# Values made once in the first stage, nine projections a step, and a new order of the last two tiles

## What was changed

The values of all tokens and all eight key-value heads are made in the first stage, as 32 tiles of 12 matmuls each, with tokens on the partitions, and are stored in DRAM. A step of attention loads its values (256 KB) instead of projecting and turning them: the value unit, its four transposes and ScalarE's two copies are gone, and nine units are left, in a new order. The PSUM banks go round in threes. The rows of decay of chunks 2 and 3 are asked for together, ahead of the store of results that stood before the second. The low parts of one half of the weights of queries and gates move from DVE to POOL. In the first stage PE no longer waits for the small vectors before its first transpose. In the output stage the products of the last tile with Wo all come before the experts of the last tile but one, and the last two tiles are worked on interleaved. The diff, cut to its core:

```diff
-UNITS = 10
+UNITS = 9
...
+            def store_v(v):
+                half, i = v // NT, v % NT
+                sp.wait_ge(v_set, v + 1)
+                sp.dma_start(v_dram[half * HG:(half + 1) * HG, i].rearrange("g s d -> s g d"),
+                             v_place(v).rearrange("p (g d) -> p g d", g=HG)).then_inc(v_count(v), 16)
...
+            sp.wait_ge(wv_lo, 2)
+            for i in (1, 2):
+                sp.dma_start(part(w_raw, i), half_piece(io["wv_t"], 1, i)).then_inc(wv_in[1], 16)
+            for v in range(8):
+                store_v(v)
...
-                    if i == 11:
-                        dve.wait_ge(trig_in, 32)
-                        rotate_tile(0)
+                    if i == V_LAG:
+                        for h in (1, 2):
+                            dve.wait_ge(w_hi, h)
+                            dve.tensor_tensor(dst(wv[0][1], h), part(w_raw, h), dst(wv[0][0], h).bitcast(F32),
+                                              ALU.subtract).then_inc(wv_lo, 1)
...
-            pe.wait_ge(small_in, 16 * (1 + 2 * B))
...
+            def values(v):
+                half, i = v // NT, v % NT
+                if i == 0:
+                    if half:
+                        pe.wait_ge(w_lo, 2)
+                    else:
+                        pe.wait_ge(wv_lo, 2)
+                pe.wait_ge(lo_set, i + 1)
+                if v >= 2:
+                    pe.wait_ge(v_set, v - 1)
+                wide(pe, pv[v % 2][:, :], [(x_parts(keep, i // NC, kt, slice(i % NC * P, (i % NC + 1) * P)),
+                                            (wv[half][0][:, kt, :], wv[half][1][:, kt, :])) for kt in range(KT)]).then_inc(v_done, 1)
+
+            def project_tile(r):
+                if r == 0:
+                    pe.wait_ge(w_lo, 3)
+                    pe.wait_ge(lo_set, NC)
+                if r == 1:
+                    pe.wait_ge(w_lo, 5)
+                if r >= 2:
+                    pe.wait_ge(rope_terms, r - 1)
+                project(pe, keep, *((wq, (r - 1) * D) if r else (wk, 0)), 0, p_proj[r % 2]).then_inc(unit_done, 1)
 
             for i in range(NT):
                 turn(i)
                 if i:
                     dt_rows(i - 1)
-                if i == 9:
-                    pe.wait_ge(w_lo, 1)
-                    pe.wait_ge(lo_set, NC)
-                    project(pe, keep, wkv, 0, 0, p_proj[0]).then_inc(unit_done, 1)
-                if i == 12:
-                    project(pe, keep, wkv, D, 0, p_proj[1]).then_inc(unit_done, 1)
+                if i >= V_LAG:
+                    values(i - V_LAG)
             dt_rows(NT - 1)
-            pe.wait_ge(w_lo, 3)
-            for h in range(HG):
-                project_q(h)
+            for v in range(NT - V_LAG, NT + TABLES_AT):
+                values(v)
             for k in (T_BIAS, T_W):
                 turn_table(k)
+            for r in range(ROPED):
+                project_tile(r)
+                values(NT + TABLES_AT + r)
+            for v in range(NT + TABLES_AT + ROPED, 2 * NT):
+                values(v)
...
+                if ahead(n):
+                    if has_last(n):
+                        sp.wait_ge(y_done, NC * n)
+                    else:
+                        sp.wait_ge(keep["v_out"], 16 * 2)
+                    load_v(g + (b + 1) // B, (b + 1) % B)
                 for c in range(NC):
-                    m = NC * n + c
-                    if more(n, c, 2):
-                        sp.wait_ge(decay_set, m + 1)
-                        nb, ncc = b + (c + 2) // NC, (c + 2) % NC
-                        load_g(g + nb // B, nb % B, ncc)
+
+                    for cc in ((0,), (1,), (2, 3), ())[c]:
+                        if more(n, cc, 2):
+                            sp.wait_ge(decay_set, NC * n + cc + 1)
+                            nb, ncc = b + (cc + 2) // NC, (cc + 2) % NC
+                            load_g(g + nb // B, nb % B, ncc)
                     if c == 0:
                         wait_ge(sp, qs_set, 3 * n)
...
-        K_UNIT, V_UNIT, Q_UNIT, GATE_UNIT = 0, 9, (2, 4, 6, 7), (1, 3, 5, 8)
+        K_UNIT, Q_UNIT, GATE_UNIT = 0, (1, 3, 5, 6), (2, 4, 7, 8)
         LAST = B * KVH - 1
 
-
-        BANKS = (0, 1, 2, 1, 0, 2, 1, 0, 2, 1)
+        BANKS = (0, 1, 2, 0, 1, 2, 0, 1, 2)
         LAST_BANKS = (0, 1, 0, 1)
...
-            def v_turn(n):
-                pe.wait_ge(v_set, n + 1)
-                pe.wait_ge(tok_saved, 2 * n + 1)
-                for c in range(NC):
-                    t = pe.transpose(p_tok[:, c, :], v_t[:, c * C:(c + 1) * C], ident[:, :])
                 t.then_inc(tok_done, 1)
 
...
                 scores(n, 0)
                 next_unit(g, b, n, K_UNIT)
                 chunk_state(n, 0)
+                next_unit(g, b, n, Q_UNIT[0])
                 gates(g, b, n, 0)
-                mix(n, 0)
-                for c in (1, 2):
-                    scores(n, c)
-                    next_unit(g, b, n, Q_UNIT[c - 1])
-                    chunk_state(n, c)
-                    gates(g, b, n, c)
-                    mix(n, c)
+                mix(g, b, n, 0)
+                scores(n, 1)
+                next_unit(g, b, n, Q_UNIT[1])
+                chunk_state(n, 1)
+                gates(g, b, n, 1)
+                mix(g, b, n, 1)
+                scores(n, 2)
                 next_unit(g, b, n, Q_UNIT[2])
+                chunk_state(n, 2)
+                next_unit(g, b, n, Q_UNIT[3])
+                mix(g, b, n, 2)
                 scores(n, 3)
-                next_unit(g, b, n, Q_UNIT[3])
+                gates(g, b, n, 2)
                 gates(g, b, n, 3)
                 k_turn(n + 1, b + 1)
-                next_unit(g, b, n, V_UNIT)
-                mix(n, 3)
-                v_turn(n + 1)
+                mix(g, b, n, 3)
 
...
-            def save_v_rows(n, b):
-                act.wait_ge(unit_done, unit(n, V_UNIT) + 1)
-                act.wait_ge(tok_done, 2 * n + 2)
-                act.activation(v_t[:, :], bank(n, b, V_UNIT)[:, :, :].rearrange("p h t -> p (h t)"), ACT.Copy).then_inc(v_set, 1)
-
...
-            def save_v(n):
-                act.wait_ge(tok_done, 2 * n + 2)
-                wait_ge(act, xw_set, 3 * n)
-                wait_ge(act, y_done, NC * n)
-                act.activation(v_tok[:, :, :], p_tok[:, :, :], ACT.Copy).then_inc(tok_saved, 1)
...
+            def w_low(w, high, g, done):
+
+                pool.wait_ge(high, 2 * g)
+                pool.tensor_tensor(dst(w[1], 2), part(w_raw, 2), dst(w[0], 2).bitcast(F32), ALU.subtract).then_inc(done, 1)
...
+            def last_two():
+                i, s = NT - 2, (NT - 2) % 2
+                wo_piece(i + 1, 1 - s, 0)
+                turn_x(i)
+                for j in range(1, NP):
+                    wo_piece(i + 1, 1 - s, j)
+                experts(i)
+                turn_x(i + 1)
+                dense(i)
+                turn_hw(i)
+                combine(i)
+                experts(i + 1)
+                dense(i + 1)
+                turn_hw(i + 1)
+                combine(i + 1)
 
```

More of the change, by code:

```diff
@@ L172, in x_part, with v_place, v_count @@
             return shared[:, b * KT:(b + 1) * KT, e, c * P:(c + 1) * P]
+        TABLES = 4
+        V_LAG, TABLES_AT = 3, 9
+        def v_place(v):
+            if v >= 2 * NT - 2:
+                return (keep["k"][:, 1, :], v_tok[:, 1, :, :].rearrange("p c d -> p (c d)"))[v - (2 * NT - 2)]
+            return xin[:, v, :] if v < NT - 2 else v_rows[v % 4]
+        early_out, place_out = sem("n_early_out"), [sem(f"n_place_out{i}") for i in range(4)]
+        def v_count(v):
+            return early_out if v < NT - 2 else place_out[v % 4] if v < 2 * NT - 2 else v_out
         @block.sync
@@ L201, in _ @@
             sp.dma_start(e_dram.rearrange("c b g h t -> (b g h) c t"), eg[:, :].rearrange("h (c t) -> h c t", t=C)).then_inc(g_out, 16)
+            for v in range(NT + TABLES, 2 * NT):
+                store_v(v)
             sp.wait_ge(g_out, 32)
+            for i in range(4):
+                sp.wait_ge(place_out[i], 16 * NT // 4)
         @block.gpsimd
@@ L221, in _ @@
                 pool.tensor_tensor(rstd[:, c0:c1], var[:, c0:c1], mhalf[:, c0:c1], ALU.pow).then_inc(rstd_set, 1)
[L222 to L225, removed]
-            add_rope(pool, keep, 0, 0, 0)
[L227 to L231, removed]
+            w_low(2, wv[1], 1)
+            w_low(3, wv[1], 2)
+            w_low(4, wk, 0)
+            w_low(5, wq, 1)
+            w_low(6, wq, 2)
+            add_rope(pool, keep, 0, 0, 0)
+            w_low(7, wg, 1)
+            w_low(8, wg, 2)
+            for r in range(1, ROPED):
                 add_rope(pool, keep, 0, 0, r)
@@ L363, in _ @@
             act.activation(eg[:, :], G[:, :], ACT.Exp).then_inc(eg_set, 1)
+            for v in range(NT + 4, NT + TABLES_AT):
+                save_v(v)
+            w_high(wg, 1, g_in, 32)
+            w_high(wg, 2, g_in, 32)
             for j, k in enumerate((T_BIAS, T_W)):
```

(132 more changed lines are left out.)

351 lines of the change are left out of this document (183 added, 168 removed).

## The computation

```python
x = hidden_states                                  # (4, 512, 512) f32
def attn(x):                                       # of layernorm(x)
    q = rope(x @ Wq.T)      # 32 heads x 128
    k = rope(x @ Wk.T)      # 8 heads x 128, each shared by 4 heads of q
    v = x @ Wv.T            # 8 heads x 128, no rope
    dt = softplus(x @ Win.T + dt_bias); g = -dt * exp(A_log_bias)
    # per chunk of 128 tokens, G = cumsum(g)
    y = (q k^T * exp(G_i - G_j) causal) @ (v * dt) + (q * exp(G)) @ state
    state = state * exp(G_last) + (k * exp(G_last - G))^T @ (v * dt)
    y = y / rms(y) * gnorm_w * silu(x @ Wg.T)
    return y @ Wo.T
x = x + attn(layernorm(x))
x = x + ffn(layernorm(x))    # x W^T + b, and softmax-weighted experts of rank 16
```

## The kernel as it stood

| | before |
|---|---|
| median of 3 runs | 1896.69 us (1889.1 to 1899.47) |
| profiled execution | 1899.84 us, span 1898.1 us |
| PE busy (matmul) | 1823.5 us, 96% |
| DVE busy | 1271.2 us, 67% |
| ACT busy | 692.1 us, 36% |
| POOL busy | 644.5 us, 34% |
| chain that ended last | PE 75%, DMA 7%, DVE 5%, issue 4%, ACT 2%, POOL 2% |

### Its profile

One profiled execution on the slowest core, in us unless ns is written; L12 is line 12 of the kernel. 1 busy time (PEld: TensorE's weight loads), 2 busy tenths in 40 slices (PEclk: granted clock), 3 DMA queues, 4 the chain that ended last, 5 costly groups with the idle time before them and its releaser, 6 DMA issues.

```text
span 1898.1 us, 27791 instructions
## 1 busy us (share of the span) xinstructions
PE 1823.5 (96%) x8856; PEld 1479.9 (78%) x8856; DVE 1271.2 (67%) x2340; ACT 692.1 (36%) x2186; POOL 644.5 (34%) x741
## 2 busy tenths in 40 slices
PE   6799999999999999999999999999979999999997
PEld 5578878787887787788787878888757888888885
DVE  7777877787787778778777867887765333333332
ACT  4533443443344444334444433443443211212111
POOL 3444444443444434444444434444411011010110
PEclk9899999999999999999999999999989999999998
DMA  4132332233233223323322232322455232322321
GB/s 157 46 106 76 97 100 62 66 96 106 70 101 103 62 63 100 106 72 99 103 63 70 95 102 69 100 72 66 145 193 167 68 100 82 96 86 80 100 80 32
DMA packets 111073, 173.54 MB, mean 91 GB/s; under 512 B 8016, under 2 KB 45904, under 8 KB 110928
## 3 DMA queue, kind: packets, MB, share of 16 engines
q1 hardware_dynamic: 110928, 171.80, 31.0%
HBM read 133.50 MB, written 38.27 MB: 90 GB/s over the span
## 4 chain that ended last, share of the span: by engine, by line
PE 75%; DMA 7%; DVE 5%; issue 4%; SPq 2%; ACT 2%; POOL 2%; ACTq 0%; DVEq 0%; POOLq 0%
PE p_proj L84 25%; PE p_kept L84 10%; PE p_tok L1236 9%; PE p_kept L1236 9%; DMA g_row<-g_scratch 6%; PE p_y L705 4%; PE p_score L84 4%; PE p_cst L690 4%; PE p_y L704 3%; PE p_qa L84 3%; PE p_f L1402 2%; SPq L609 2%; POOL q L113 1%; PE p_tok L673 1%; DVE z L848 1%
## 5 line engine op out<-in xcount | busy, mean ns | idle before, releaser
L113 POOL TENSOR_TENSOR q<-rope_a,rope_b 128x512 f32<-128x512 f32 x128 | 166.5, 1301 | 348.7 <-DVE rope_b L105 213.8
L84 PE MATMUL p_proj<-shared,wq_hi 128*128 128x512 f32 x744 | 251.9, 399 | 0.0
L84 PE MATMUL p_proj<-wg_hi,shared 128*128 128x512 f32 x528 | 189.8, 440 | 0.0
L942 ACT ACTIVATE probs<-g_row,stab 128x128 f32<-128x128 f32 x512 | 163.9, 402 | 57.9 <-POOL g_row L1064 57.9
L705 PE MATMUL p_y<-v_tok,probs 128*128 128x128 f32 x1024 | 182.2, 275 | 0.0
L84 PE MATMUL p_proj<-shared,wkv_hi 128*128 128x512 f32 x496 | 172.8, 410 | 0.0
L84 PE MATMUL p_kept<-wg_hi,shared 128*128 128x512 f32 x496 | 168.1, 420 | 0.0
L967 ACT ACTIVATE square<-p_y 128x128 f32<-128x128 f32 x512 | 134.2, 279 | 87.5 <-PE p_y L705 81.6
L84 PEld LDWEIGHTS p_proj<-shared,wq_hi 128*128 128x128 f32 x744 | 139.9, 188 | 32.3
L848 DVE SCALAR_TENSOR_TENSOR z<-p_y,srstd,gate 128x128 f32<-128x128 f32 x512 | 143.5, 341 | 27.7 <-issue 20.4
L705 PEld LDWEIGHTS p_y<-v_tok,probs 128*128 128x128 f32 x1024 | 150.1, 192 | 2.9
(11 more groups left out here) (198 smaller groups left out, 4204.9 us busy)
## 6 DMA issues: line engine op xcount, KB each, us to landing
g_row<-g_scratch SPq DMA_DIRECT2D x128, 256.0 KB, 6.0
z_scratch<-z_st SPq DMA_DIRECT2D x256, 128.0 KB
w_raw<-z_scratch SPq DMA_DIRECT2D x62, 512.0 KB, 6.6
e_row<-e_scratch SPq DMA_DIRECT2D x96, 256.0 KB, 4.0
w_raw<-in_wq_t SPq DMA_DIRECT2D x16, 512.0 KB, 8.2
w_raw<-in_wg_t SPq DMA_DIRECT2D x16, 512.0 KB, 5.7
w_raw<-in_wo_t SPq DMA_DIRECT2D x12, 512.0 KB, 6.0
w_raw<-in_wkv_t SPq DMA_DIRECT2D x8, 512.0 KB, 5.1
```

The costliest lines, as they stand in the source:

```text
L84: mm = pe.matmul(out, lhs[a], rhs[e], start=(i == 0 and j == 0), stop=(i == len(pairs) - 1 and j == 2))
L113: pool.tensor_tensor(out, keep["rope_a"][:, s, :], keep["rope_b"][:, s, :], ALU.add).then_inc(keep["roped"], 1)
L942: e = act.activation(probs[:, c % 2, h, :], g_row[:, c % 2, h, :], ACT.Exp, bias=stab[:, b % 2, c, T_BIAS, h:h + 1])
```

## Measured

Change in run time: -3.3%.

The kernel after takes 1833.43 us (median of 4 runs, 1832.61 to 1835.63) against 1897.1 us before (median of 4, 1889.1 to 1899.47): a ratio of 0.9673, 95% interval 0.9644 to 0.9703, so 63.7 us less. The profiled span is 1832.2 us against 1898.1 us.

A forecast was written before the change was run, and what follows sets the result against it. PE was taken to bound the kernel wherever the change acts. Gains of about 40 us (transposes and wait), 14 us (first stage) and 4 us (last tiles) sum to 58 us, less 8 us for new waits: 1847 us, range 1825 to 1873 us.

The forecast's parts named there:

- Transposes and the wait ahead of them: Attention steps: four value transposes cost 0.65 us a step, 21 us, plus 19.3 us waiting for ScalarE's copy; about 40 us gained.
- a danger that would be held off: Attention chain: the row of decay that took 7.03 us to land is asked for earlier, which should hold off the DMA wait.
- Eight us taken off for new waits: Shorter attention step: DVE's share rises from 79% to 87%, with small waits of PE on it; 8 us off the gain.
- The first stage: Value projections moved to the start, 87 us, fill PE's idle time there; 14 of 26 us taken as gained.
- The last two tiles: Last slice of the page: busy 7 tenths, 14 of 47 us idle; interleaving gives some 4 us.
- The strongest way to the other side: Attention: DVE's order or POOL's extra halves add 2 us waits in 31 steps, first stage fills nothing; about 1912 us; slower 0.04.

## Review

### Why the prediction was right, and where a step of it was not

The forecast was 1847 us in a range of 1825 to 1873 us, and the kernel takes 1833.4 us. The direction and the size held; the reason given for the largest term was wrong in half of it, and that term came near its size by luck.

**The main cause.** PE is the bound, and the gain is time in which PE turned values, waited, or ran at low clock. By the profiles, of the 65.9 us by which the span shrank some 32 us are waits and low clock in the steps of attention, 13 us the transposes, 12 us the first stage and 8 us the last two tiles. The largest of them came from the order of one DMA queue. With only the rows of decay asked for ahead of the stores (and of the loads of weights that follow them in every fourth step), the kernel before took 1870.4 us instead of 1894.3 us, and the time that its 31 steps spent over their best fell from 35 to 8 us.

**Transposes and the wait ahead of them: 40 us forecast, 45.8 us found, for another reason.** The prediction charged the transposes 0.65 us a step, 21 us in all, and took PE's 19.3 us of waiting there (18.5 us for the value copy by the row) for the cost of ScalarE's copy. What was found is 13.3 us of transposes and 32 us of waits and low clock: the first part was too high and the second too low, and the sum hid it. With the turn and the second copy left out of the kernel before, the kernel was only 11.0 us faster: the best step fell from 40.33 to 39.91 us, 0.43 us rather than 0.65, and PE then waited 19.4 us for the next step's split query. The copy was only the last link. Ahead of it, the queue issued a row of decay behind four stores, and in the six step ends that hold 15.3 of PE's 16.3 us of waits between 160 and 1330 us behind two loads of weights as well. GpSimd waited for the row, in order, and the rotated query and all that follows it were late. With the rows early, the new output stage and no turn together in the kernel before, the steps were 9.3 us over their best in sum, against 41.9 us with the turn alone left out. The prediction did name the row in the chain, as a danger that would be held off; it did not see that it was the cause of the waits which it had credited to the turn.

**Eight us taken off for new waits: none came.** VectorE's share rose to 86%, as forecast (87%), and 30 of the 31 steps take 37.09 to 37.10 us, which is 40.33 - 2.80 - 0.43 us. (A step counts from its first score to the next step's.) A busy share of 86% on another engine cost nothing here.

**The first stage: 14 us forecast, 12.1 us found.** The stretch from 60 to 80 us, in which PE had been busy 8.8 us, is full, and the first score comes 74.7 us later for 86.8 us of work moved in. PE stood 26.7 us ahead of the first score before and 16.2 us after; 2.2 us of this is the start, where PE's first transpose came at 11.55 us and now comes at 9.40 us. Another 2.1 us is clock: while PE was busy there before, it had 1.2 GHz for some 4 us.

**The last two tiles: 4 us forecast, 7.9 us found,** and 8.5 us when the new output stage was tried alone.

**The strongest way to the other side** was said to be VectorE's order or GpSimd's extra work leaving PE waiting in the shorter step. That danger was real, but it hung on the rows: with the rows asked for late in the new kernel it took 1948.7 us, 54 us more than the kernel before measured beside it. The same order of the queue that costs 24 us in the old kernel costs 115 us in the new one. Of these, 63 us went when GpSimd's wait for the row was moved behind the small operations on which VectorE's result hangs (1885.8 us), where the kernel before has it: the change had put the wait ahead of them. In the other 52 us the work moved to GpSimd has a part: with the wait moved, 12.6 of PE's 36.2 us of waiting come right behind GpSimd's low part of the query weights. With early rows the steps run at their best all the same. So the earlier rows are no extra of this change; without them it is a loss. The 1912 us that the prediction gave for this way does not come out of its terms: 1896.7 us, less 40 and 4 us, plus 31 waits of 2 us, is 1915 us.

**The clock.** The mean granted clock rose from 0.985 to 0.994 of full. Counted as time at 2.4 GHz, the low clock (1.2 GHz) took 28.8 us of the span before and 10.9 us after. Of these 10.1 and 6.6 us fall where PE stood idle anyway, so (28.8 - 10.1) - (10.9 - 6.6) = 14 us of the gain is clock, and it is part of the figures above. With late rows in the new kernel the mean was 0.969; PE waited 3.96 us in one step there, and the clock was at 1.2 GHz for 6.8 us from within that wait on, where twelve products that take 2.80 us at 2.4 GHz took 4.40 us. The Trainium skill, TensorE: Matmul & The Clock Gate, section What's actually happening, tells of these two levels, half rate when idle and full when busy, and the trace agrees.

**How one queue stops an engine elsewhere.** The stores wait in the queue's issuing engine for VectorE's turned result, and a row whose place is already free stands behind them; four stores then take 2.86 us to issue. In the kernel before, the row for the second chunk went out 9.2 us after its place was free, on average over the steps; asked for ahead of the stores it went out 0.15 us after. The Trainium skill, DMA: Bandwidth & Descriptors, section Anatomy of one DMA — SWDGE (gpsimd) path, puts it so: "DMA engines do not wait on semaphores", the issuing sequencer does, ahead of the dispatch. The trace agrees with these 9.2 us, in which the row was not issued at all. In the new kernel with late rows GpSimd in turn stood 6.85 us on one row while the small operations behind it had their input. The Trainium skill, PSUM — Partial Sum Buffer, section Engine vs sequencer instructions, calls the queues of ScalarE, VectorE and GpSimd strict FIFO; the 63 us that moving this wait gave back bear it out.

**Left open.** How much of the small waits that went last (6.2 us between the old kernel with early rows, the new output stage and no turn, which took 1851.3 us, and the kernel after) belongs to the new order of units, to VectorE's relief from half of the weights, or to the missing value copy was not tried apart. Nor were the parts of the 12 us in the first stage, the shares of the stores and of the loads of weights in the lateness of the rows, and the shares of the late row and of GpSimd's moved work in the 52 us.

### What to carry to other kernels

A wait is named by its last link: before you count it as the cost of the operation next to it, follow it to the DMA or store at its head, and test by removing the operation alone. In a queue that issues in order, put loads on which the next step depends ahead of stores that wait for this step's results, and on an in-order engine put a wait for a DMA behind short work that others need. When a step is reordered and made shorter, look again at each latency that fitted into the old one: the same late row cost 24 us in the old step of 40 us and 115 us in the new one of 37 us, and 63 us of that hung on where GpSimd waits for it.

### What had not been expected of the hardware

Four transposes of 128x128 f32 whose durations are 0.27 us each lengthen a step by 0.43 us, 0.11 us each. The chain showed them as 0.65 us, from the start of the first (741.12 us) to the end of the last, but the next product started at 741.53 us already. A stop of PE is paid more than once. In the new kernel with the rows asked for late, PE's 31 steps were 111.5 us over their best in sum, and PE stood for 66.9 us of that by the trace. The clock fell to 1.2 GHz at these stops and stayed there for a while after them; counted as time at 2.4 GHz that is 47.4 us, 9.5 us of it while PE stood anyway. So stops and clock make 66.9 + 37.9 = 104.8 of the 111.5 us, and more than a third of that is clock. A short stop can be enough: in the kernel before, PE stood 2.33 us (281.07 to 283.40 us) and then ran at 1.2 GHz from 283.95 to 287.36 us, where twelve products of a projection took 3.78 us in place of 2.80 us.
